# TensorE takes the attention steps by twos: two scores, then two steps of values

### What does this kernel compute?

```python
q = (x @ wq.T).reshape(B, S, N_HEADS, QK_HEAD)
q_nope, q_pe = (q[..., :NOPE], q[..., NOPE:])
q_pe = apply_rope(q_pe, cos, sin)
kv = x @ wkv_a.T
kv_lat, k_pe = (kv[..., :KV_RANK], kv[..., KV_RANK:])
q_lat = jnp.einsum('bshd,hdc->bshc', q_nope, wkv_b_h[:, :NOPE])
kv_cache = rmsnorm(kv_lat, kv_norm_w)
scores = (jnp.einsum('bshc,btc->bsht', q_lat, kv_cache) + jnp.einsum('bshr,btr->bsht', q_pe, k_pe)) * SCALE
scores = jnp.where(causal[None, :, None, :], scores, NEG_INF)
attn = jax.nn.softmax(scores, axis=-1)
out_lat = jnp.einsum('bsht,btc->bshc', attn, kv_cache)
out = jnp.einsum('bshc,hdc->bshd', out_lat, wkv_b_h[:, NOPE:])
return out.reshape(B, S, N_HEADS * VDIM) @ wo.T
```

### What was edited?

The loop over the steps goes by pairs (k0, k0 + 1). TensorE first issues the scores of steps k0+2 and k0+3, each behind the same waits as before. Then it does the values of steps k0-4 and k0-3, each followed by its step's side work. Where k0 has a projection, the projection stands ahead of both value steps. The orders of the other engines, the buffers, the semaphores and the operations are those of before.

```diff
@@ -761,54 +761,65 @@
             reader = [("qn_ok", 2)]
+
+            def new_scores(p, k):
+                nk = (k + 2) % STEPS
+                if nk % 6 == 0:
+
+                    pe.wait_ge(s["q_lo_ok"], p * UNITS + steps[nk]["unit"] + 1 + UNITS * (k + 2 == STEPS))
+                if p * STEPS + k > 0:
+                    pe.wait_ge(s["exped"], p * STEPS + k)
+                score(nk)
+
+            def side_work(p, k):
+                nonlocal reader
+                for what, j in sides(p, k):
...
             for p in range(PAIRS):
-                for k in range(STEPS):
-                    nk = (k + 2) % STEPS
-                    if p * STEPS + k + 2 < PAIRS * STEPS:
-                        if nk % 6 == 0:
-
-                            pe.wait_ge(s["q_lo_ok"], p * UNITS + steps[nk]["unit"] + 1 + UNITS * (k + 2 == STEPS))
-                        if p * STEPS + k > 0:
-                            pe.wait_ge(s["exped"], p * STEPS + k)
-                        score(nk)
-                    before = [what for what, j in sides(p, k)] == ["project"]
-                    if not before and p * STEPS + k >= LAG:
-                        add_values(p, k - LAG)
-                    for what, j in sides(p, k):
...
-                    if before and p * STEPS + k >= LAG:
-                        add_values(p, k - LAG)
+                for k0 in range(0, STEPS, 2):
+                    for k in (k0, k0 + 1):
+                        if p * STEPS + k + 2 < PAIRS * STEPS:
+                            new_scores(p, k)
+                    projects = "project" in [what for what, j in sides(p, k0)]
+                    if projects:
+                        side_work(p, k0)
+                    for k in (k0, k0 + 1):
+                        if p * STEPS + k >= LAG:
+                            add_values(p, k - LAG)
+                        if not (projects and k == k0):
+                            side_work(p, k)
```

More of the change, by code:

```diff
@@ L763, in _ @@
             reader = [("qn_ok", 2)]
-            for p in range(PAIRS):
-                for k in range(STEPS):
-                    nk = (k + 2) % STEPS
-                    if p * STEPS + k + 2 < PAIRS * STEPS:
-                        if nk % 6 == 0:
-                            pe.wait_ge(s["q_lo_ok"], p * UNITS + steps[nk]["unit"] + 1 + UNITS * (k + 2 == STEPS))
-                        if p * STEPS + k > 0:
-                            pe.wait_ge(s["exped"], p * STEPS + k)
-                        score(nk)
-                    before = [what for what, j in sides(p, k)] == ["project"]
-                    if not before and p * STEPS + k >= LAG:
-                        add_values(p, k - LAG)
-                    for what, j in sides(p, k):
[L779 to L809, removed]
-                    if before and p * STEPS + k >= LAG:
-                        add_values(p, k - LAG)
@@ new lines, in new_scores @@
+            def new_scores(p, k):
[8 more added lines that the diff above has]
+                for what, j in sides(p, k):
+                    for name, value in reader:
+                        pe.wait_ge(s[name], value)
+                    if what == "project":
+                        if j == UNITS:
+                            pe.wait_ge(s["w_split"], p + 2)
+                        project(j % UNITS)
+                        reader = [("qn_ok", p * UNITS + j + 1)]
+                    elif what == "turn_query":
+                        pe.wait_ge(s["roped"], p * UNITS + j + 1)
+                        turn_query(j % 2)
+                        reader = [("q_lo_ok", p * UNITS + j + 1)]
+                    elif what == "absorb":
+                        pe.wait_ge(s["head_w"], p * 64 + 128)
+                        absorb()
+                        reader = [("absorbed_sb", p + 2)]
+                    elif what == "turn_wo":
+                        pe.wait_ge(s["head_v"], p * 64 + 64)
+                        for h in range(2):
+                            for a in range(KT):
+                                m = pe.transpose(shared[:, h * D + a * P:h * D + (a + 1) * P],
+                                                 wo_sb[:, a, h, :], ident[:, :])
+                        m.then_inc(s["wo_turned"], 1)
+                        reader = [("wo_T_ok", p + 1)]
+                    elif what == "value_map":
+                        for h in range(2):
+                            m = pe.matmul(shared[:, 0:D], wvb[:, h, :], wo_T[:, h, :], start=h == 0, stop=h == 1)
+                        m.then_inc(s["gmapped"], 1)
+                        reader = [("gmap_sb", p + 1)]
+                    elif what == "turn_out":
+                        turn_out(p * UNITS + j, j % 2)
+                        reader = [("out_T_ok", p * UNITS + j + 1)]
```

### What did one profiled run look like?

The page is one execution under the profiler, slowest core; times in us unless marked ns, Lnnn a source line. Parts: engine busy times, 40 slices in busy tenths (PEclk is TensorE's granted clock), DMA queues, the critical chain, the costliest instruction groups (busy, mean ns, idle before and its releaser), DMA issues.

```text
span 1124.7 us, 28103 instructions
## 1 busy us (share of the span) xinstructions
PE 1005.5 (89%) x10846; PEld 856.6 (76%) x10846; DVE 895.9 (80%) x1667; ACT 789.1 (70%) x1222; POOL 575.5 (51%) x974
## 2 busy tenths in 40 slices
PE   5578998999889988997999799979998997899996
PEld 3467887888778877876888688868887885677875
DVE  5567988798888888987898789878888996667565
ACT  1257888788878887886888778878887884333221
POOL 3524555456545554555465445545555642465532
PEclk9689999999999999999999999999999999999999
DMA  4039999999899999999999999999989997001100
GB/s 116 0 82 180 174 179 157 181 182 172 159 179 178 162 166 192 174 156 176 170 178 163 166 176 175 169 160 193 174 156 171 181 187 170 19 1 37 38 10 29
DMA packets 594194, 159.99 MB, mean 142 GB/s; under 512 B 580880, under 2 KB 593808, under 8 KB 594064
## 3 DMA queue, kind: packets, MB, share of 16 engines
q1 hardware_dynamic: 594064, 158.23, 81.0%
HBM read 13.47 MB, written 2.10 MB: 14 GB/s over the span
## 4 chain that ended last, share of the span: by engine, by line
PE 38%; DVE 31%; DMA 13%; POOL 10%; issue 4%; ACT 2%; SPq 1%; POOLq 0%; DVEq 0%; ACTq 0%
DMA probT<-prob 12%; DVE prob L1291 11%; DVE scores L1283 7%; PE scores L708 5%; DVE negmax L1286 5%; PE scores L710 4%; PE scores L709 4%; PE scores L623 3%; PE latent L731 2%; PE scores L624 2%; PE scores L625 2%; PE shared L623 2%; PE shared L624 2%; PE shared L625 2%; PE latent L733 2%
## 5 line engine op out<-in xcount | busy, mean ns | idle before, releaser
L1291 DVE TENSOR_TENSOR prob<-prob 128x640 f16<-128x640 f32 (+7 forms) x384 | 368.1, 959 | 1.5 <-ACT prob L966 1.5
L1017 ACT ACTIVATE prob<-scores,negmax 128x640 f32<-128x640 f32 (+7 forms) x384 | 330.0, 859 | 12.5 <-DVE negmax L1283 6.3
L966 ACT ACTIVATE prob<-prob 128x640 f16<-128x640 f32 (+7 forms) x384 | 309.1, 805 | 11.9 <-ACT prob L1017 0.4
L708 PE MATMUL scores<-kT_hi,q_hi 128*128 128x512 f32 (+2 forms) x688 | 279.8, 407 | 11.5 <-DVE q_lo L1271 8.2
L731 PE MATMUL latent<-v_hi,probT 128*128 128x65 f16 x2176 | 246.0, 198 | 47.5 <-DMA probT<-prob 46.6
L1283 DVE CUSTOM_DVE_ANT_0 scores<-scores,mask 128x640 f32<-128x640 f32 (+7 forms) x256 | 219.4, 857 | 78.9 <-PE scores L710 78.0
L731 PEld LDWEIGHTS latent<-v_hi,probT 128*128 128x128 f16 x2176 | 198.4, 97 | 101.0 <-DMA probT<-prob 61.8
L709 PE MATMUL scores<-kT_lo,q_hi 128*128 128x512 f32 (+2 forms) x688 | 246.5, 358 | 0.0
L710 PE MATMUL scores<-kT_hi,q_lo 128*128 128x512 f32 (+2 forms) x688 | 246.2, 358 | 0.0
L732 PE MATMUL latent<-v_lo,probT 128*128 128x64 f16 x2176 | 242.4, 193 | 0.0
L733 PE MATMUL latent<-v_hi,probT 128*128 128x65 f16 x2176 | 241.1, 194 | 0.0
(11 more groups left out here) (189 smaller groups left out, 1895.9 us busy)
## 6 DMA issues: line engine op xcount, KB each, us to landing
probT<-prob SPq DMA_TRANSPOSE x384, 4.2
out_T<-L_attn_x SPq DMA_DIRECT2D x4, 512.0 KB, 4.0
wqn<-L_attn_wq SPq DMA_DIRECT2D x8, 256.0 KB, 4.1
wo_sb<-L_attn_wo SPq DMA_DIRECT2D x16, 128.0 KB, 3.3
x_res<-L_attn_x SPq DMA_DIRECT2D x4, 512.0 KB, 3.9
out<-result SPq DMA_DIRECT2D x8, 256.0 KB, 2.1
wqr<-L_attn_wq SPq DMA_DIRECT2D x16, 64.0 KB, 3.6
w_int<-L_ffn_wq_down SPq DMA_DIRECT2D x2, 352.0 KB, 4.0
```

Of the source, the lines that this page charges most:

```text
L708: pe.matmul(dst, qh, kh, start=True, stop=False)
L966: return act.activation(dst, src, ACT.Copy, **kw)
L1017: act.activation(prob[:, k % PROB_SLOTS, 0:w], scores[:, k % SCORE_SLOTS, 0:w], ACT.Exp, bias=negmax[:, r, part:part + 1], scale=-1.0 if s ...
L1291: dve.tensor_tensor(split_of(k, 1), prob[:, k % PROB_SLOTS, 0:w], split_of(k, 0), ALU.subtract)\
```

### How long did it take before?

| what | before |
|---|---|
| median of 3 runs (lowest to highest) | 1124.06 us (1122.89 to 1126.65) |
| the profiled execution: its own time, its span | 1126.53 us, 1124.7 us |
| TensorE busy, granted clock | 1005.5 us (89%), 0.976 |
| VectorE busy, ScalarE busy, GpSimd busy | 895.9 us (80%), 789.1 us (70%), 575.5 us (51%) |
| from 112 to 945 us (833 us): TensorE, VectorE, ScalarE busy | 766.92, 709.11, 681.02 us |
| ScalarE waiting for a projection (qn), in the whole span | 48.6 us, 56 times |
| ScalarE waiting for turned outputs (out_T), for turned queries (q_hi) | 32.8 us, 41 times; 26.5 us, 37 times |
| VectorE waiting for scores of steps off the diagonal (negmax) | 46.8 us, 34 times |
| TensorE's scores waiting for the low half of the query (q_lo) | 8.2 us, 20 times |

### What happened to the run time?

Slower: a run takes 3.4% more time than it did.

With the scores and the values taken by twos the kernel takes 1163.9 us (1161.93 to 1164.86), against 1124.1 us before: 39.8 us or 3.5% slower, ratio 1.0345 with an interval of 1.0323 to 1.0366.

A forecast was written before the change was run, and what follows sets the result against it. No engine alone was taken to bound the attention stage; engines hand steps round three score buffers. 58 less 17 less 20 gave some 21 us more, close to all on the path: 1124 to about 1143 us, 8 in 10 between 1112 and 1172.

The forecast's parts named there:

- Direction: slower, with chance 0.65: Whole kernel: 1143 us predicted against 1124; chance of slower 0.65, faster 0.27, within 0.3% 0.08.
- The query chain: Query turn to low half, 1.77 us: without the score that covered it, about 1.0 us idling in some 58 turns, 58 us.
- ScalarE's late side work: ScalarE, working in order, gets turned queries, projections and turned outputs a score later and can't split probabilities while waiting; no size.
- The odd score can't start before its buffer's exponential.: Attention stage's score buffers: given as the reason that close to all of the some 21 us is on the path.
- Transposes, 20 us back: Even step's values come one score later, so half of TensorE's 46.6 us of waiting for transposed probabilities may go.
- Changes between values and scores, 17 us back: TensorE: every second change from float16 values to float32 scores goes, about 0.09 us on 192 changes, 17 us.
- The strongest way to the other side, 1105 us: TensorE's idle time hides the query chain, VectorE's waits shrink, switches and transposes give their 37 us in part; faster 0.27.

### Why the prediction had the direction right and the size wrong

The main cause of the measured outcome: the change puts TensorE's side work (projections, output turns, query turns) behind the second score of a pair, and ScalarE takes this side work up at a fixed place of its own order, ahead of the next high half and the next exponential. The second score of the next pair waits for that exponential, so the engines wait for each other in a ring: in the chain of waits that ended last, a score came directly behind an exponential 80 times, and not once in the kernel before. With the side work put between the two scores, and the scores and values still in twos as far as that allows, the kernel took 1122.3 us, 0.9984 of before. With TensorE's order of the change kept, and only ScalarE's copies of projections and turned outputs moved one step later, it took 1135.8 us: 28 of the 39.8 us came back, and that link was gone from the chain again.

- **Direction: slower, with chance 0.65.** Right: 1163.9 us is within 1112 to 1172, but the likeliest case, 1143 us, had less than half of the loss: 19 us forecast (its sum gave 21 us and took nearly all of it), 39.8 us measured. The size missed by three terms: one cost too high, two gains that never came, and one cost left out altogether.
- **The query chain (query turn, high half, low half, the next unit's first score), 58 us as about 1.0 us in each of 58 turns.** The mechanism was right, the size was not. TensorE's wait for the low half of the query rose by 31 us, from 8.2 to 39.4 us, in 45 waits. One of them, in the trace of after, is 0.86 us long, but in 19 of 64 units no wait shows. The forecast also held the chain's length fixed at 1.77 us, and it shrank: in the unit of before, VectorE began the low half 0.45 us after the high half of the query had ended (701.70 to 702.15), since it was still at other work. After, it stood idle for that high half in all 64 units, where it had done so in 12, and in the unit at 696 us of that trace the turn's end (696.29) and the low half's (697.65) are 1.36 us apart. With the query turn alone put between the scores 26 us came back.
- **ScalarE's late side work, said in one sentence and priced at nothing.** This is the step that failed. The prediction said that ScalarE gets turned queries, projections and turned outputs a score later and can't split probabilities while it waits, and its sum has no term for it. ScalarE's three waits for side work grew by 75 us, from 107.9 to 183.1 us, and VectorE's wait for ScalarE from 8.0 to 130.9 us. With ScalarE's copies of projections and turned outputs one step later, and nothing else changed, VectorE's wait for high halves of the probabilities fell from 75.4 to 5.2 us and 28 us came back. The waits of before gave the warning: 48.6, 32.8 and 26.5 us of ScalarE waiting for projections, turned outputs and turned queries say that it already reached them ahead of TensorE in 56, 41 and 37 of 64 cases. In such a case a piece that comes later makes ScalarE's idle time longer. The Trainium skill, "TensorE: Matmul & The Clock Gate", section "Architectural detail: the array is 16× 32×32, not 1× 128×128", states that the queues of ScalarE and VectorE are strictly first in, first out. The trace agrees: ScalarE sat idle for 1.30 us before the copy of a projection, with a high half behind it whose exponential had ended at 700.24, before that idle time began.
- **"The odd score can't start before its buffer's exponential."** Said, and right, but used as a reason that a loss passes through, and not as a loss. TensorE waited 22.4 us for exponentials by the matmuls and 52.5 us by the weight loads, where there had been 0.3 and 0.6 us. With values back between the scores in the pairs with a turn, the weight load's wait fell to 5.0 us and the time to 1145.0 us. The two figures can differ so because the end of a matmul's record is modelled, and idle time is counted from it. The Trainium skill, "Perfetto Trace Analysis", section "Tensor Engine Instruction (MATMUL, LD_WEIGHTS)", says that the end reported for TensorE is computed from the size. In this trace the modelled busy time does overlap itself: matmuls 0.24 us apart are shown as 0.40 us long.
- **Transposes, 20 us back.** The wait did fall, by 23.2 us, from 46.6 to 23.4 us. It was no gain in the kernel's time: TensorE waited elsewhere instead, 31 us more for the low half of the query and 22 us more for exponentials. With the side work between the scores the wait was 32.6 us, at no measurable gain either.
- **Changes between values and scores, 17 us back.** With the side work between the scores and the changes halved, the kernel gained between nothing and 0.3% (3.8 us), transposes included. That kernel had a new cost too, TensorE's waits for GpSimd's part of the turns (36.1 us where there were 11.5), so 17 us aren't refuted, but no run shows them. The loss at the start of a score isn't tied to the change of type, as the last section shows.
- **The strongest way to the other side, 1105 us.** VectorE was fed two scores at a time, as it said, and its waits for the scores of diagonal steps fell from 78.0 to 15.7 us. But they were replaced by 130.9 us of waits for ScalarE.

The sum added gains and losses of one engine's idle time as though each went straight to the end. Here the engines wait for each other, and in the chain of after the new ring, by the exponential, is the link that the chain of before doesn't have.

What stays open: how much of the 13.4 us left with ScalarE's later copies is the query turn (or the pair of scores by itself), what the twos would gain with the side work exactly where it was, and which part of the 19 us that the alternating values give back comes from the value step leaving the ring.

### What carries over to other kernels?

When one engine's order is regrouped, go through each thing that other engines take from it at fixed places of their own orders, the small side pieces first. Where the receiving engine's waits for them are already in the profile, a shift by one step is idle time there, and all that stands behind it in that engine's order is late too. Then look whether the regrouped engine needs some of that late work to go on: if so, follow the ring round once and add up its length, instead of adding up separate gains and losses. A count of how often each link between two engines stands in the chain, before and after, tells whether a new ring has formed.

### What did the runs show of the hardware?

The first float32 score matmul after float16 values held TensorE 0.33 us (702.88 to 703.21 in the trace of before) where the next took 0.24, and I had put this down to the change of type. In the kernel after, a score that follows another score, but waited for an exponential, shows the same. TensorE's timeline there (start us, us, operation):

```profile
703.38 0.28 PE L710 MATMUL scores<-kT_hi,q_lo 128*128 128x256 f32 x1
703.71 0.50 PE L708 MATMUL scores<-kT_hi,q_hi 128*128 128x512 f32 x1
704.05 0.39 PE L709 MATMUL scores<-kT_lo,q_hi 128*128 128x512 f32 x1
```

The last matmul of the score before starts at 703.38, and others of its shape take 0.12 us from start to start, so it is over at about 703.50. The exponential that the next score needs is done at 703.67, the first matmul starts at 703.71 and the next one 0.34 us later. So in these two places some 0.1 us is paid, once after values and once after a wait between two float32 scores. A score that follows another without a wait doesn't pay it: in the same trace its first two matmuls start at 698.87 and 699.10, 0.23 us apart. Taking steps by twos saves it only where the second score needn't wait.
